# All scores of a batch in one group on six PSUM banks, all its weighted values in another

## The diff under test

For the batches 1 to 14, all scores are made after share 5, and all values after share 15. The scores take six banks, one of them the bank of the projected values and one that of the weighted values: `score_ps` grows to 3,072 columns, of which `v_ps` and `y_ps` become parts, and the second half of the projected values goes to the first of those banks. The weighted scores of heads 4 to 7 are written over their decays instead of into `probs`. Values are projected behind the queries. VectorE weighs in two calls of two operations between the first two rotary products, and the order of its other work changes; GpSimd does the low part of the context behind the first rotation.

```diff
-SHARES = ((1, 0), (1, 1), (2, 0), (0, 0), (0, 1), (2, 1))
+SHARES = ((1, 0), (1, 1), (0, 0), (0, 1), (2, 0), (2, 1))
+SCORES_AT, VALUES_AT = 5, 15
...
-    score_ps = bank("score_ps", 2048)
+    score_ps = bank("score_ps", 3072)
...
+    v_ps, y_ps = score_banks[:, 4, :], score_banks[:, 5, :]
     qk_ps = bank("qk_ps", 1024)
-    v_ps = bank("v_ps")
-    y_ps = bank("y_ps")
...
+    def all_rows(c, pairs=1):
+        n = c // 2 * 2
+        return score_banks[:, n:n + 2, c % 2 * L:(c % 2 + pairs) * L]
+    def later_rows(c, pairs=1):
+        return score_banks[:, 4:6, c * P:(c + pairs) * P]
+    def weights(b, n):
+        return decays[:, n, :] if at_once(b) and n >= 4 else probs[:, n % 4, :]
...
             def scan(b, n):
-                if b.n >= 1:
+                if b.n >= 1 and at_once(b - 1) and n >= 4:
+                    dve.wait_ge(y_mm, (b - 1).after(KC, n // 2 + 1))
+                elif b.n >= 1:
                     dve.wait_ge(probs_done, (b - 1).after(KC, n // 2 + 1))
...
+            def weigh_half(b, i):
+                if i == 0:
+                    dve.wait_ge(y_mm, (b - 1).after(KC, KC))
+                dve.wait_ge(decay_done, b.after(NH, 4 * i + 4))
+                if i == 0:
+                    weigh(b, 0, 1, all_rows(0, 2), P, DW)
+                    weigh(b, 0, 3, later_rows(0, 2), 0, P).then_inc(probs_done, 2)
+                else:
+                    weigh(b, 1, 3, later_rows(2, 2), 0, P)
+                    weigh(b, 1, 4, all_rows(2, 2), P, DW).then_inc(probs_done, 2)
+            def weigh(b, i, parts, source, at, to):
+                dve.wait_ge(s_mm, b.after(KC, parts))
+                into, four = (probs, decays)[i], slice(4 * i, 4 * i + 4)
+                return dve.tensor_tensor(into[:, four, at:to].rearrange("p (c n) t -> p c n t", n=2),
+                                         source.rearrange("p n (c t) -> p c n t", c=2),
+                                         decays[:, four, at:to].rearrange("p (c n) t -> p c n t", n=2), ALU.mult)
...
             def middle(b, last):
                 add_memory(b - 2)
                 norm_stats(b - 2, 1)
-                weigh_pair(b - 1, 0)
-                weigh_pair(b - 1, 1)
                 rope_parts(b, 0)
+                weigh_half(b - 1, 0)
+                weigh_half(b - 1, 1)
                 rope_parts(b, 1)
                 clear_f(b)
                 scans(b, 0, 1)
-                weigh_pair(b - 1, 2)
-                weigh_pair(b - 1, 3)
-                token_gates(b)
-                gate_v(b, 0)
-                y_low(b - 1, 0)
+                rope_parts(b, 2)
+                scans(b, 2, 3)
+                rope_parts(b, 3)
                 if last:
                     token_stats()
                     token_means()
-                scans(b, 2, 3)
-                if not last:
-                    scans(b, 4, 5)
-                rope_parts(b, 2)
-                rope_parts(b, 3)
-                scans(b, 4 if last else 6)
+                y_low(b - 1, 0)
+                scans(b, 4)
                 y_low(b - 1, 1)
+                token_gates(b)
+                gate_v(b, 0)
...
                 else:
+                    scans(b, 5, 6)
+                    gate_v(b, 1)
                     sum_gates(b + 1)
-                    gate_v(b, 1)
                     scans(b, 7)
...
+            def all_scores(b):
+                pe.wait_ge(probs_done, (b - 1).after(KC, KC))
+                pe.wait_ge(v_done, b.after(NT, NT))
+                pe.wait_ge(res_done, (b - 1).after(NT, NT))
+                pe.wait_ge(gates_added, (b + 1).after(1, 1))
+                pe.wait_ge(qk_in[0], b.after(MOVED, MOVED))
+                score_all(all_rows(0), 0)
+                score_all(all_rows(1), 1).then_inc(s_mm, 1)
+                score_later(later_rows(0), 0)
+                score_later(later_rows(1), 1).then_inc(s_mm, 1)
+                pe.wait_ge(qk_in[1], b.after(MOVED, MOVED))
+                score_later(later_rows(2), 2)
+                score_later(later_rows(3), 3).then_inc(s_mm, 1)
+                score_all(all_rows(2), 2)
+                score_all(all_rows(3), 3).then_inc(s_mm, 1)
...
             def attend(b, g):
-                if g == 4:
-                    scores(b, 0)
-                    scores(b, 1)
-                elif g == 10:
-                    weighted_values(b, 0)
-                    weighted_values(b, 1)
-                    scores(b, 2)
-                    scores(b, 3)
-                elif g == 21:
-                    weighted_values(b, 2)
-                    weighted_values(b, 3)
+                if g == SCORES_AT:
+                    all_scores(b)
+                elif g == VALUES_AT:
+                    for c in range(KC):
+                        weighted_values(b, c)
```

More of the change, by code:

```diff
@@ L240, in layer_program, with at_once, pair_banks, v_bank @@
     MOVED = 16 * 2 * NT * 2
-    def in_fours(b):
+    def at_once(b):
         return b.i is not None or 1 <= b.n <= B - 2
-    def pair_banks(b, c):
-        n = c % 2 * 2 if in_fours(b) else 0
-        return score_banks[:, n:n + 2, 0:DW]
+    def pair_banks():
+        return score_banks[:, 0:2, 0:DW]
+    def all_rows(c, pairs=1):
[5 more added lines that the diff above has]
+        return decays[:, n, :] if at_once(b) and n >= 4 else probs[:, n % 4, :]
+    def v_bank(b, j):
+        if b.i is None and b.n == 0 and j == 1:
+            return y_ps
+        if j == 1 and (b.i is not None or b.n >= 2):
+            return turn[0]
+        return v_ps
     def value_bank(i):
@@ L441, in move @@
                 n, g = 1 - r // 2, r % 2
-                if r != 1 or b.n == 0:
-                    sp.wait_ge(rot_done, b.after(NB, r + 1))
+                sp.wait_ge(rot_done, b.after(NB, r + 1))
                 for c in range(2):
@@ L514, in body @@
                 if b.within(B):
[L515 to L519, removed]
+                    for r in range(NB):
+                        move(b, r)
                 if b.n == B - 1:
@@ L764, in split_w1 @@
                     act.wait_ge(qk_mm, NB * B)
+                    act.wait_ge(v_mm, NT * B)
                 else:
@@ L799, in expert_normalize @@
                 elif n == 0 and by_bank(e):
-                    act.wait_ge(qk_mm, NB * (B - 1))
+                    act.wait_ge(v_mm, NT * (B - 1))
                 for m in range(NM):
@@ L909, in rotate @@
                 pool.wait_ge(rope_done, b.after(NB, r + 1))
-                if b.n >= 1 and r in (0, 2):
-                    pool.wait_ge(s_mm, (b - 1).after(KC, r + 2))
+                if b.n >= 1 and r == 0:
+                    pool.wait_ge(s_mm, (b - 1).after(KC, 2))
+                elif b.n >= 1 and r == (2 if b.n == 1 and b.i is None else 1):
+                    pool.wait_ge(s_mm, (b - 1).after(KC, KC))
                 a, s = rot_a[r], rot_b[r % 2]
@@ L945, in body @@
                     split_w2(Step(0), 0)
-                if 2 <= b.n <= B - 1:
-                    context_low(b - 1)
                 if b.n == 0:
@@ L953, in body @@
                     rotate(b, 0)
+                    if b.n >= 2:
+                        context_low(b - 1)
                     rotate(b, 1)
@@ L1101, in gate_v @@
                     dve.wait_ge(y_mm, (b - 2).after(KC, KC))
-                src = y_ps if b.n == 0 and j == 1 else v_ps
+                src = v_bank(b, j)
                 dve.tensor_tensor(v_sb[b.odd][:, j, :].rearrange("p (h d) -> p h d", h=NH),
@@ L1131, in weigh_pair @@
                 n = c % 2 * 2
-                dve.tensor_tensor(probs[:, n:n + 2, :], pair_banks(b, c), decays[:, 2 * c:2 * c + 2, :],
+                dve.tensor_tensor(probs[:, n:n + 2, :], pair_banks(), decays[:, 2 * c:2 * c + 2, :],
                                   ALU.mult).then_inc(probs_done, 1)
+            def weigh_half(b, i):
[14 more added lines that the diff above has]
+                                         decays[:, four, at:to].rearrange("p (c n) t -> p c n t", n=2), ALU.mult)
             def y_low(b, i):
@@ L1451, in project_share @@
                 (n, j), part = (FIRST_SHARES if b.n <= 1 else SHARES)[g // KC], g % KC
-                spare = b.n == 0 and j == 1
                 if part == 0 and n == 2 and j == 0:
@@ L1455, in project_share @@
                         pe.wait_ge(v_done, (b - 1).after(NT, NT))
-                elif part == 0 and n == 2 and not spare:
+                elif part == 0 and n == 2 and b.n == 1:
                     pe.wait_ge(v_done, b.after(NT, 1))
@@ L1467, in project_share @@
                     tok = slice(j * P, (j + 1) * P)
-                    mm = exact_product(pe, (y_ps if spare else v_ps)[:], xT_hi[b.odd][:, part, tok], xT_lo[b.odd][:, part, tok],
+                    mm = exact_product(pe, v_bank(b, j)[:], xT_hi[b.odd][:, part, tok], xT_lo[b.odd][:, part, tok],
                                        wqkv_hi[:, part, n * D:(n + 1) * D], wqkv_lo[:, part, n * D:(n + 1) * D],
```

(25 more changed lines are left out.)

## What the kernel has to compute

```python
q, k, v = heads(Wq), heads(Wk), heads(Wv)          # of the RMS-normed x
q, k = _apply_rope(q, cos, sin), _apply_rope(k, cos, sin)
def step(M, inp):
    q_t, k_t, v_t, f_t, g_t, o_t = inp
    M = M * f_t[..., None, None] + g_t[..., None, None] * scale * (k_t[..., :, None] * v_t[..., None, :])
    y_t = jnp.einsum('bhd,bhde->bhe', q_t, M) * o_t[..., None]
    return (M, y_t)
...
x = _layernorm(x + attention(x))
x = _layernorm(x + cross_memory(x, ctx_1024))
x = _layernorm(x + experts(x))
```

## The kernel as it stood

| what | value |
|---|---|
| median of three runs | 1237.32 us (1235.83 to 1238.31) |
| profiled execution, its own time | 1238.27 us |
| span in its profile | 1236.5 us |
| granted TensorE clock, mean | 0.999 |
| busy: PE, PEld | 1214.1 us (98%), 1009.4 us (82%) |
| busy: DVE, POOL, ACT | 789.0 us (64%), 739.7 us (60%), 455.4 us (37%) |
| PE busy from 120 to 480 us | 40.0 of each 40 us |
| DVE busy from 120 to 480 us | 34.3 to 37.3 of each 40 us |

### Profiler output for the unedited kernel

One profiled execution on the slowest core, in us unless ns is written; L12 is line 12 of the kernel. 1 busy time (PEld: TensorE's weight loads), 2 busy tenths in 40 slices (PEclk: granted clock), 3 DMA queues, 4 the chain that ended last, 5 costly groups with the idle time before them and its releaser, 6 DMA issues.

```text
span 1236.5 us, 18974 instructions
## 1 busy us (share of the span) xinstructions
PE 1214.1 (98%) x6682; PEld 1009.4 (82%) x6682; DVE 789.0 (64%) x1201; ACT 455.4 (37%) x597; POOL 739.7 (60%) x519
## 2 busy tenths in 40 slices
PE   8988999999999999999999999999999999999998
PEld 7877888888888888778888888888888888888886
DVE  5898898989898999844534544634634535445424
ACT  5223333333333332544434443534434444344420
POOL 4876666666666665568357275294385384472651
PEclk9999999999999999999999999999999999999999
DMA  8777877877777776526325235155073073162310
GB/s 283 158 152 166 166 162 156 163 165 163 164 161 165 163 161 134 172 103 246 102 83 213 87 122 193 69 183 189 13 254 128 0 280 102 55 232 96 121 50 34
DMA packets 178106, 179.51 MB, mean 145 GB/s; under 512 B 44732, under 2 KB 121484, under 8 KB 178060
## 3 DMA queue, kind: packets, MB, share of 16 engines
q1 hardware_dynamic: 177548, 178.64, 52.9%
q10 hardware_dynamic: 512, 0.26, 0.1%
HBM read 137.55 MB, written 17.18 MB: 125 GB/s over the span
## 4 chain that ended last, share of the span: by engine, by line
PE 57%; DVE 1%; POOL 0%; ACT 0%; issue 0%; POOLq 0%; DVEq 0%; ACTq 0%
PE score_ps L87 7%; PE score_ps L89 7%; PE score_ps L88 7%; PE v_ps L87 5%; PE v_ps L89 5%; PE qk_ps L89 5%; PE qk_ps L88 5%; PE v_ps L88 5%; PE qk_ps L87 5%; PE y_ps L87 2%; PE y_ps L88 2%; PE y_ps L89 2%; DVE stats_b L1299 0%; ACT xn L802 0%; DVE yT_lo L1138 0%
## 5 line engine op out<-in xcount | busy, mean ns | idle before, releaser
L1013 POOL TENSOR_TENSOR w_lo<-w_raw,w_hi 128x2048 fp32r<-128x2048 f32 x31 | 143.2, 4620 | 97.9 <-ACT w_hi L767 97.9
L1342 DVE CAST hid_hi<-score_ps 128x512 fp32r<-128x512 f32 x62 | 42.8, 690 | 192.9 <-ACT score_ps L807 192.9
L1095 DVE TENSOR_TENSOR_SCAN decays<-f_all,diag 128x384 f32<-128x384 f32 x128 | 157.6, 1270 | 0.6
L1005 POOL TENSOR_TENSOR w_lo<-w_raw,w_hi 128x2048 fp32r<-128x2048 f32 x32 | 147.6, 4614 | 12.3 <-ACT w_hi L777 12.3
L87 PE MATMUL qk_ps<-xT_parts,wqkv_hi 128*128 128x256 f32 x512 | 147.3, 288 | 2.5 <-ACT c_both L695 1.5
L88 PE MATMUL qk_ps<-xT_parts,wqkv_hi 128*128 128x256 f32 x512 | 144.7, 283 | 0.0
L89 PE MATMUL qk_ps<-xT_parts,wqkv_lo 128*128 128x256 f32 x512 | 144.7, 283 | 0.0
L1342 DVE CAST hid_hi<-v_ps 128x512 fp32r<-128x512 f32 x62 | 42.7, 689 | 142.2 <-ACT v_ps L807 142.2
L807 ACT ACTIVATE v_ps<-v_ps,b_cols 128x512 f32<-128x512 f32 x64 | 42.4, 662 | 191.3 <-PE v_ps L89 191.2
L87 PEld LDWEIGHTS qk_ps<-xT_parts,wqkv_hi 128*128 128x128 f32 x512 | 97.8, 191 | 11.2 <-issue 5.5
L807 ACT ACTIVATE score_ps<-score_ps,b_cols 128x512 f32<-128x512 f32 x64 | 42.2, 659 | 171.2 <-PE score_ps L89 170.2
(11 more groups left out here) (233 smaller groups left out, 3172.7 us busy)
## 6 DMA issues: line engine op xcount, KB each, us to landing
w_raw<-in_w SPq DMA_DIRECT2D x64, 1024.0 KB, 7.5
f_all<-f_dram SPq DMA_DIRECT2D x16, 1024.0 KB, 5.0
qkT<-rot SPq DMA_DIRECT2D x256, 64.0 KB, 2.0
xT_raw<-in_xT SPq DMA_DIRECT2D x16, 512.0 KB, 12.3
x_both<-in_x SPq DMA_DIRECT2D x16, 512.0 KB, 11.1
f_all<-f_dram SPq DMA_DIRECT2D x16, 512.0 KB, 6.1
c_both<-in_ctx_in SPq DMA_DIRECT2D x16, 512.0 KB, 12.9
x_both<-x_dram SPq DMA_DIRECT2D x8, 1024.0 KB, 4.9
```

The lines of the kernel that those rows point to most:

```text
L1005: pool.tensor_tensor(w2_lo[s % 2][:], w2_raw[s % 2][:], w2_hi[s % 2][:].bitcast(F32), ALU.subtract)\
L1013: pool.tensor_tensor(w1_lo[s % 2][:], w1_raw[s % 2][:], w1_hi[s % 2][:].bitcast(F32), ALU.subtract)\
L1095: dve.tensor_tensor_scan(decays[:, n, :], f_all[:, n, :], diag[:], 0.0, ALU.mult, ALU.add).then_inc(decay_done, 1)
L1342: dve.tensor_copy(high, up_ps[c % 2][:]).then_inc(hid_hi_done, 1)
```

## Forecast, written ahead of the run

TensorE was taken to bound the attention stage: 7.8 us gained over 14 batches by the vanished cut, 7 us lost to waits on VectorE, nearly the whole gain; 1235.5 us was predicted, range 1229.5 to 1242.

## Timing with the edit

New time over old: 1.0068, so slower.

| what | before | after |
|---|---|---|
| median, six runs of each | 1237.14 us | 1243.87 us (1242.45 to 1249.08) |
| ratio to before, 95% interval | | 1.0068 (1.0056 to 1.0080) |
| profiled execution: its time, its span | 1238.27, 1236.5 us | 1243.14, 1241.3 us |
| a batch of the loop | 31.35 us | 31.43 us |
| body of the last batch | 33.77 us | 38.96 us |

Slower by 0.68%, and outside the forecast range. The last two rows are distances between VectorE's second residual additions (`add_residual(b - 1, 1)`) in the timeline: from 199.83 to 450.66 us before and from 198.32 to 449.79 us after, eight batches each; and the one from 482.11 to 515.88 us before, from 481.07 to 520.03 us after.

What follows compares the result with a forecast made beforehand.

Steps and rivals of the forecast that it cites:

- What the vanished cut gives: Middle cut into TensorE's projections, values then scores: 0.56 us saved for entering, switching and leaving, 7.8 us over 14 batches.
- VectorE takes it back: All four pairs weighed between the first two rotary products: TensorE waits 0.4 to 0.6 us per batch, 7 us in all.
- Slack of microseconds in the later work (values, low parts, output projection): Work later in the batch: has microseconds to spare under the new order.
- last batches that shift by a microsecond either way: The last batches: the new order moves them by a microsecond either way.
- The strongest way to the other side: Weighing of strided halves, or rotary product behind it, late by another 0.4 us per batch: 1242 us; slower by over 0.2%: 0.22.

## Afterwards

### Why the prediction was wrong

1235.5 us was forecast (1229.5 to 1242), with a chance of 0.22 for slower by over 0.2%; 1243.87 us was measured. The main cause of the outcome is one step that the change took along with the others: in the last batch's body it put the token statistics for the first expert behind VectorE's fourth rotary product. That body grew from 33.77 to 38.96 us, 5.2 us, where the two profiled spans differ by 4.8 us. With the statistics put back early, and everything else of the change kept, the kernel took 1.0004 of the time before; with the statistics put late in the old kernel, and nothing else changed, it took 1.0062, beside 1.0068 for the whole change.

Point by point:

- **What the vanished cut gives: right.** Scores and values interrupt the projections twice per batch instead of three times, and 0.56 us per batch was forecast for the cut that vanishes. With the new wait taken out of the loop, by moving VectorE's second rotary product between the halves of the weighing, a batch takes 30.84 us against 31.35 us, 0.51 us less. The Trainium skill, on the page TensorEngine Tiling (Array Packing), section Key Properties, says that a change of tiling mode drains TensorE; these 0.51 us agree with it, as the scores (64 rows) and values (64 columns) take as many matmuls as before.
- **VectorE takes it back: right in the loop.** All four pairs' weighing ahead of the second rotary product was forecast to hold the projection 0.4 to 0.6 us per batch, 7 us in all. In the loop's batch at 304.58 us the projection waits 0.43 us and starts 0.59 us late, and a batch came out at 31.43 us, 0.08 us longer than before. Moving that product between the halves of the weighing took the wait away. That the waits add up to 7.6 us in all, near 7 us, is in part luck: 12 batches have one of 0.18 to 0.46 us, 4.7 us together, and 2.9 us come from two waits in one body.
- **Slack of microseconds in the later work (values, low parts, output projection), and last batches that shift by a microsecond either way: wrong.** This is the step that failed: the last body shifted by 5.2 us. In the loop the slack was there, as no batch of it waits for a low part. But in the last body a chain through three engines hangs on VectorE's place in line: statistics on VectorE, scale on GpSimd, normalization on ScalarE, and behind the normalization, in ScalarE's own order, the second high part of the weighted values, though its operand was ready 11 us earlier. Counted from the residual that opens the body, the statistics moved from 16.5 to 21.1 us, and the output projection waited 1.19 + 3.68 us for its low parts instead of 1.85 us. With the high part moved ahead of the normalization on ScalarE, the 3.68 us wait went, and the last body took 36.58 us beside 39.34 us of the change; the time, 1.0034 of before beside 1.0054, is lower, but not clear of the noise of these runs. The Trainium skill, on the page PSUM — Partial Sum Buffer, section Engine vs sequencer instructions, says that the queues of ScalarE, VectorE and GpSimd are strictly first in, first out; the trace agrees, as that high part began at 509.67 us, right behind the normalization, with its operand complete at 498.8 us.
- **Not in the sum at all: the clock.** Behind the 3.68 us wait TensorE ran 5.7 us at 1.2 instead of 2.4 GHz, and the matmuls stood 0.43 instead of 0.23 us apart: 2.6 us beyond the wait itself.
- **The sum itself.** 7.8 us gained and 7 us waited leave 0.8 us, or 1236.5 us; the forecast of 1235.5 us holds 1 us more for which it has no term.
- **The strongest way to the other side**, the weighing or the rotary product behind it running later by 0.4 us per batch for 1242 us, named nearly the right time for the wrong reason: the weighing took 3.45 us where 3.5 us was estimated, and the second rotary product ended 12.2 us into the batch where 12.1 us was.

What stays open: the two profiled spans differ by 4.8 us, the medians by 6.7 us. The other executions of the changed kernel show a mean clock of 0.995 to 0.998, where the profiled one has 0.997, so more stretches at the lower clock are likely; where they lie isn't recorded. With the statistics early and the second rotary product between the halves, the kernel came out at 0.9975 of before where 0.995 was expected: its last body is still 1.6 us longer than before (35.40 against 33.77 us), which is half of the difference. In its profiled execution the other half lies in the first 201 us, which took 1.5 us longer than before, with a mean clock of 0.98 in the first 105 us; why the clock fell there in some executions and not in others isn't explained, and nothing was tried on it.

### What to carry to other kernels

When a change reorders an engine's program, go through the body that differs from the loop, the last one above all, and ask for each moved instruction which other engine's next instruction stands behind its result, not only who reads it. An engine that works its list in order makes everything behind a waiting instruction late, whether it needs the result or not. Once a loop is even, a wait of a few microseconds in one of its passes decides the outcome, and on TensorE it can cost nearly as much again by the clock behind it: here 2.6 us beside 3.3 us of waits.

### What the runs showed of the hardware

The granted clock of TensorE fell to half behind single waits as short as 1.79 us (in the changed kernel with the statistics early: the wait ended at 100.34 us, and from about 101.5 to 105 us the clock was 0.50), and behind one of 2.06 us (0.72 over 6 us, with the statistics early and the second rotary product between the halves). It stayed at full speed behind a wait of 0.89 us, but also behind longer ones: 2.10 us in the kernel before (up to 89.55 us) and 2.30 us in the kernel with both of those moves (up to 139.06 us). So the length of a wait doesn't decide it alone. Nor is the fall the same in every execution of one program: around the end of the same 3.68 us wait the changed kernel had 6.8 us at half clock in one profiled execution, and in another it still had its matmuls 0.23 us apart right behind the wait and a mean of 0.83 over the 10 us from 510 us on.

```profile
510.00:520.00 10.00, 8.66 (x37) 6.97 (x38) 9.31 (x10) 4.96 (x7) 4.56 (x1) 0.83 0.18 46
```

One scan on VectorE, whose two operands lie in SBUF, took 4.82 us in the last body of the changed kernel, where one takes 0.94 us alone; GpSimd worked beside it on SBUF from 512.12 us for 4.54 us. No wait of TensorE in this trace names it.

```profile
512.66 4.82 DVE L1116 TENSOR_TENSOR_SCAN decays<-f_all,diag 128x384 f32<-128x384 f32 x1
...
518.58 0.94 DVE L1116 TENSOR_TENSOR_SCAN decays<-f_all,diag 128x384 f32<-128x384 f32 x1
```

```profile
512.12 4.54 POOL L1019 TENSOR_TENSOR w_lo<-w_raw,w_hi 128x2048 fp32r<-128x2048 f32 x1 [2.57 <-ACT w_hi L784]
```
